# Two head groups of the probs-by-values product share one PSUM bank, and the steps of a batch behind attention are done in 2, 1, 1 and 1 pieces

**Profiler page.** The page is one execution under the profiler, slowest core; times in us unless marked ns, Lnnn a source line. Parts: engine busy times, 40 slices in busy tenths (PEclk is TensorE's granted clock), DMA queues, the critical chain, the costliest instruction groups (busy, mean ns, idle before and its releaser), DMA issues.

```text
span 616.2 us, 11885 instructions
## 1 busy us (share of the span) xinstructions
PE 510.0 (83%) x3769; PEld 215.6 (35%) x3770; DVE 446.8 (73%) x1068; ACT 410.2 (67%) x918; POOL 263.5 (43%) x534
## 2 busy tenths in 40 slices
PE   3547999889989998999899899989998834999960
PEld 1301223223222322233232223322322324999950
DVE  7689988687878787778878887888882153777650
ACT  2305888578767776787787777777777612788850
POOL 6400503235462455436355523614323142277764
PEclk9957999899999999999999999999999965999985
DMA  6445219721341152115213411531100003122200
GB/s 158 119 143 175 79 45 271 220 78 36 103 138 36 37 189 73 49 36 187 57 37 107 135 36 35 190 87 38 40 15 3 1 24 80 42 67 55 68 30 15
DMA packets 48657, 51.35 MB, mean 83 GB/s; under 512 B 8174, under 2 KB 36305, under 8 KB 48604
## 3 DMA queue, kind: packets, MB, share of 16 engines
q1 hardware_dynamic: 45756, 46.19, 25.6%
q0 software_dynamic: 2272, 4.24, 2.1%
q10 hardware_dynamic: 576, 0.27, 0.2%
HBM read 28.64 MB, written 22.00 MB: 82 GB/s over the span
## 4 chain that ended last, share of the span: by engine, by line
PE 61%; POOL 10%; DVE 9%; issue 8%; ACT 4%; DMA 4%; SPq 2%; POOLq 0%; ACTq 0%; DVEq 0%
PE ps L1269 16%; PE ps L1231 9%; PE ps L1249 7%; PE ps L1259 5%; PE ps L1487 5%; PE ps L1496 5%; DVE negm L736 4%; POOL routed L575 3%; ACT probs L1053 3%; PE ps L1343 2%; PE ps L1301 2%; DMA ks<-k_rows 2%; PE ps L1296 1%; POOL parts L517 1%; PE ps L1284 1%
## 5 line engine op out<-in xcount | busy, mean ns | idle before, releaser
L736 DVE TENSOR_REDUCE negm<-ps 128x1 f32<-128x512 f32 x480 | 312.6, 684 | 75.3 <-PE ps L1231 73.0
L1053 ACT ACTIVATE probs<-ps 128x512 f32<-128x512 f32 x512 | 278.1, 597 | 97.9 <-PE ps L1259 97.8
L1231 PE MATMUL ps<-ks,qs 64*128 64x512 bf16 x512 | 188.8, 397 | 19.9 <-DMA ks<-k_rows 12.0
L1249 PE MATMUL ps<-qs,ks 64*128 64x512 bf16 x512 | 159.7, 385 | 11.3 <-ACT probs L1053 11.3
L1259 PE MATMUL ps<-q_low,k_low 64*128 64x512 bf16 x512 | 150.9, 381 | 0.0
L1269 PE MATMUL ps<-probs,vs 128*32 128x512 f32 x1024 | 136.5, 605 | 0.0
L1231 PEld LDWEIGHTS ps<-ks,qs 64*128 64x128 bf16 x512 | 46.7, 94 | 103.6 <-DVE negm L736 43.4
L536 POOL CAST negm_p<-negm 128x16 bf16<-128x16 f32 x32 | 6.3, 195 | 135.6 <-DVE negm L736 114.7
L1163 ACT ACTIVATE rest<-ps,probs 128x128 f32<-128x128 f32 x156 | 44.9, 382 | 12.8 <-PE ps L1487 12.6
L1259 PEld LDWEIGHTS ps<-q_low,k_low 64*128 64x128 bf16 x512 | 43.9, 95 | 23.8 <-issue 0.7
L642 POOL DMA_INDIRECT out<-oT,out_number x36 | 37.4, 1038 | 15.6 <-issue 10.4
(11 more groups left out here) (176 smaller groups left out, 597.3 us busy)
## 6 DMA issues: line engine op xcount, KB each, us to landing
qs<-q_rows SPq DMA_DIRECT2D x64, 128.0 KB
ks<-k_rows SPq DMA_DIRECT2D x64, 128.0 KB
q_rows<-parts SPq DMA_DIRECT2D x14, 384.0 KB, 3.2
k_rows<-parts SPq DMA_DIRECT2D x14, 384.0 KB, 4.0
probs<-routed SPq DMA_DIRECT2D x39, 65.0 KB, 1.8
x_sb<-z SPq DMA_DIRECT2D x8, 256.0 KB, 5.5
w_sb<-w SPq DMA_DIRECT2D x1, 2048.0 KB, 9.9
q_rows<-parts SPq DMA_DIRECT2D x7, 256.0 KB, 3.5
```

What stands on the lines that cost most here:

```text
L736: V.tensor_reduce(negm[:, v % 2, i % 2, i // (2 * QB), i // 2 % QB:i // 2 % QB + 1], ps[:, max_bank(v, i), :], AX.X, ALU.max, negate=True) ...
L1053: A.activation(probs[:, GRP * (kc % 2) + head, :], ps[:, exp_bank(s, i), :], ACT.Exp, scale=SCALE)\
L1231: T.matmul(ps[:, bank, :], qs[r, g, j, P * qb:P * (qb + 1)], ks[r, g, j, :], start=True, stop=True).then_inc(sm["max_ok"], 1)
L1249: T.matmul(ps[:, exp_bank(s, i), :], ks[r, g, j, keys], qs[r, g, j, :], start=True, stop=False)
```

**Old kernel.**

| what | value |
| --- | --- |
| median of three runs | 616.23 us |
| the profiled execution's own time, its span | 618.14 us, 616.2 us |
| TensorE busy (matmuls) | 510.0 us, 83% |
| VectorE busy | 446.8 us, 73% |
| ScalarE busy | 410.2 us, 67% |
| GpSimd busy | 263.5 us, 43% |
| share of the chain that ended last: TensorE, GpSimd, VectorE | 61%, 10%, 9% |
| from 95 to 480 us: granted clock of TensorE in windows of 55 us | 0.97 to 1.00 |

**Task.**

```python
zn = (z - mu) / jnp.sqrt(var + 1e-05) * ln_w + ln_b
qkv = (zn @ W_qkv + b_qkv).reshape(b, n, 3, H, DH)
...
scores = jnp.einsum('bhqd,bhkd->bhqk', q, k) * scale
attn = jax.nn.softmax(scores, axis=-1)
msa = jnp.einsum('bhqk,bhkd->bhqd', attn, v)
out = msa_cat @ W_proj + b_proj
return z + out
...
h = jax.nn.gelu(xf @ w1e + b1e, approximate=False)
y = h @ w2e + b2e
...
x = _layernorm(x + _L0_attn_ref(x, ...), axis=-1)
x = _layernorm(x + _L0_ffn_ref(x, ...), axis=-1)
```

**Change tried.** Groups g and g+1 of a pair now write to the same PSUM bank: the values of an odd group stand 16 columns further in their block of 32 than those of an even one, with zeros elsewhere, and the products of both groups accumulate, so that the bank is copied once for two groups, and the tile holds two pairs in place of four groups. The transposes to tokens become eight per batch, four for each of two halves with one normalisation each. The transposes to channels, the projection and the residual of a batch are each done in one piece, with one copy between. The weights of the projection and the bias of the values are put in the order of the pairs ahead of the kernel. Steps of the gate and of the batch two ahead stand in other slots. After the last batch the steps are done in halves (not shown).

```diff
+CW = 16
...
-GATE_AT = {(3, 2, 0): (0, 1), (3, 2, 1): (2,), (3, 2, 2): (3,), (3, 2, 3): (4,), (3, 3, 0): (5,), (3, 3, 1): (6,),
-           (3, 3, 2): (7,)}
-PROJECT_AT = {(1, 1): 0, (1, 2): 1, (1, 3): 2, (2, 1): 3}
-TOKENS_AT = {(0, 1): 0, (0, 2): 1, (0, 3): 2, (1, 0): 3}
-RESIDUAL_AT = {(1, 2): 0, (1, 3): 1, (2, 0): 2, (2, 2): 3}
+GATE_AT = {(3, 2, 0): (0, 1), (3, 2, 1): (2, 3), (3, 2, 2): (4,), (3, 2, 3): (5,), (3, 3, 0): (6,), (3, 3, 2): (7,)}
+TOKENS_AT = {(0, 1): 0, (0, 2): 1}
+CHANNELS_AT = (0, 3)
+PROJECT_AT = (1, 1)
+RESIDUAL_AT = (1, 2, 0)
+STATS_AT = {(1, 2, 1): 0, (1, 2, 3): 1, (1, 3, 1): 2, (1, 3, 3): 3}
...
-            pool.memset(vs[:, :, :, :, DH:DH + 1], 1.0).then_inc(sm["cleared"], 1)
+            for g in range(NG):
+                one = CW * (g % 2) + DH
+                pool.memset(vs[:, g, :, :, one:one + 1], 1.0).then_inc(sm["cleared"], 1)
...
                 src = v_all[:, QB * b:QB * (b + 1), GRP * DH * g:GRP * DH * (g + 1)]
-                pool.tensor_copy(vs[:, g, :, :, 0:DH], src.rearrange("p c (j d) -> p c j d", d=DH))\
+                at = CW * (g % 2)
+                pool.tensor_copy(vs[:, g, :, :, at:at + DH], src.rearrange("p c (j d) -> p c j d", d=DH))\
                     .then_inc(sm["vs_ok"], 1)
...
-                        x1_of(b - 1, (2, 3))
...
-                        x1_of(b - 1, (0, 1))
+                        x1_of(b - 1, range(QB))
...
-            def by_head(ob, qb):
-                return ps[:, qb if is_last(ob) else MISC, :].rearrange("p (h c) -> p h c", c=HW)
-            def row_sums(ob, qb):
-                dve.wait_ge(sm["tr_ok"], QB * ob + qb + 1)
-                V.reciprocal(rec[:, qb, :], by_head(ob, qb)[:, :, DH]).then_inc(sm["rec_ok"], 1)
-            def normalise(ob, qb):
-                dve.wait_ge(sm["rec_ok"], QB * ob + qb + 1)
-                V.tensor_tensor(o_sb[:, qb, :].rearrange("p (h d) -> p h d", d=DH), by_head(ob, qb)[:, :, 0:DH],
-                                rec[:, qb, :].rearrange("p (h o) -> p h o", o=1).to_broadcast([P, H, DH]),
-                                ALU.mult).then_inc(sm["norm_ok"], 1)
-            def residual(ob, qb, y):
-                t = QB * ob + qb
-                dve.wait_ge(sm["proj_ok"], t + 1)
-                bank = 4 + qb if is_last(ob) else MISC
-                V.tensor_tensor(y[:, qb, 0:D], ps[:, bank, P:2 * P], x_sb[:, bass.ds(t, 1), :]
-                                .rearrange("p o d -> p (o d)"), ALU.add).then_inc(sm["y_ok"], 1)
+            def by_head(ob, half):
+                bank = half if is_last(ob) else MISC
+                return ps[:, bank, :].rearrange("p (h c) -> p h c", c=CW)
+            def row_sums(ob, half):
+                dve.wait_ge(sm["tr_ok"], 2 * ob + half + 1)
+                V.reciprocal(rec[:, 2 * half:2 * half + 2, :].rearrange("p t h -> p (t h)"),
+                             by_head(ob, half)[:, :, DH]).then_inc(sm["rec_ok"], 1)
+            def normalise(ob, half):
+                two = slice(2 * half, 2 * half + 2)
+                dve.wait_ge(sm["rec_ok"], 2 * ob + half + 1)
+                V.tensor_tensor(o_sb[:, two, :].rearrange("p t (h d) -> p (t h) d", d=DH),
+                                by_head(ob, half)[:, :, 0:DH],
+                                rec[:, two, :].rearrange("p t h -> p (t h)").rearrange("p (h o) -> p h o", o=1)
+                                .to_broadcast([P, 2 * H, DH]), ALU.mult).then_inc(sm["norm_ok"], 1)
+            def residual(ob):
+                dve.wait_ge(sm["proj_ok"], ob + 1)
+                V.tensor_tensor(y_sb[:, :, 0:D], ps[:, MISC, :].rearrange("p (t d) -> p t d", d=D),
+                                x_sb[:, QB * ob:QB * (ob + 1), :], ALU.add).then_inc(sm["y_ok"], 1)
...
-                if (g, kc) in RESIDUAL_AT:
-                    t = RESIDUAL_AT[g, kc]
-                    if i == 0:
-                        if t == 0:
-                            dve.wait_ge(sm["token_ok"], b)
-                            dve.wait_ge(sm["later_zb"], b if not last else b - 1)
-                        residual(b - 1, t, y_sb)
-                    if i == 2:
-                        y_stats(b - 1, t, y_sb)
+                if (g, kc, i) == RESIDUAL_AT:
+                    dve.wait_ge(sm["token_ok"], b)
+                    dve.wait_ge(sm["later_zb"], b if not last else b - 1)
+                    residual(b - 1)
+                if (g, kc, i) in STATS_AT:
+                    y_stats(b - 1, STATS_AT[g, kc, i], y_sb)
                 if (g, kc) in TOKENS_AT and i == 1:
-                    t = TOKENS_AT[g, kc]
-                    if t == 0:
-                        dve.wait_ge(sm["max_used"], MAXES * (s + 2) + 4 * kc + i + 1)
-                    row_sums(b - 1, t)
-                    normalise(b - 1, t)
+                    half = TOKENS_AT[g, kc]
+                    dve.wait_ge(sm["max_used"], MAXES * (s + 2) + 4 * kc + i + 1)
+                    row_sums(b - 1, half)
+                    normalise(b - 1, half)
...
-            def copy_pv(s, g, b=None):
-                act.wait_ge(sm["pv_ok"], QB * (s + 1))
-                if g == 0 and b is not None:
-                    act.wait_ge(sm["tr_ok"], QB * b)
-                A.activation(oT[:, g, :], ps[:, 6, :], ACT.Copy).then_inc(sm["pv_copied"], 1)
+            def copy_pv(n):
+                act.wait_ge(sm["pv_ok"], 2 * QB * (n + 1))
+                if n >= 2:
+                    act.wait_ge(sm["tr_ok"], 2 * (n // 2))
+                A.activation(oT[:, n % 2, :], ps[:, 6, :], ACT.Copy).then_inc(sm["pv_copied"], 1)
             def copy_mrow(v):
                 act.wait_ge(sm["mT_ok"], v + 1)
                 A.activation(mrow[:, :], ps[0:MROW, MISC, 0:P], ACT.Copy).then_inc(sm["mrow_ok"], 1)
-            def copy_oT(ob, qb):
-                act.wait_ge(sm["oT_ok"], QB * ob + qb + 1)
-                bank, oT_ = (4 + qb, x1T[:, P * qb:P * (qb + 1)]) if is_last(ob) else (MISC, oT_sb[:, :])
-                A.activation(oT_, ps[:, bank, 0:P], ACT.Copy).then_inc(sm["oT_copied"], 1)
+            def copy_oT(ob):
+                act.wait_ge(sm["oT_ok"], ob + 1)
+                if ob > 0:
+                    act.wait_ge(sm["logits_ok"], ob)
+                A.activation(x1T[:, :], ps[:, MISC, :], ACT.Copy).then_inc(sm["oT_copied"], 1)
...
-                        if kc == 1 and not (first and g == 0):
-                            copy_pv(s - 1, (g - 1) % NG, None if first else b)
+                        if kc == 1 and g % 2 == 0 and s > 0:
+                            copy_pv(s // 2 - 1)
                         if kc == 1 and not (last and g == NG - 1):
                             act.wait_ge(mrow_in[g], MROWS * (b + 1))
                             copy_mrow(s + 1)
                         exps(s, kc, 0)
                         exps(s, kc, 1)
                         if not first:
-                            if (g, kc) in PROJECT_AT:
-                                copy_oT(b - 1, PROJECT_AT[g, kc])
+                            if (g, kc) == CHANNELS_AT:
+                                copy_oT(b - 1)
                             if (g, kc) == (3, 1):
                                 copy_x1T(b - 1)
                         if later:
+                            if (g, kc) == (2, 1):
+                                later_znT(b)
                             if (g, kc) == (2, 2):
-                                later_znT(b)
+                                later_copy(b, 0, first)
                             if (g, kc) == (2, 3):
-                                later_copy(b, 0, first)
+                                later_copy(b, 1, first)
                             if (g, kc) == (3, 0):
-                                later_copy(b, 1, first)
-                            if (g, kc) == (3, 2):
                                 later_values(b)
...
             def pv(s, g, kc):
                 if kc == 0:
                     pe.wait_ge(sm["vs_ok"], s + 1)
-                    if not (isinstance(s, int) and s == 0):
-                        pe.wait_ge(sm["pv_copied"], s)
+                    if g % 2 == 0 and s > 0:
+                        pe.wait_ge(sm["pv_copied"], s // 2)
                 pe.wait_ge(sm["exp_ok"], MAXES * s + GRP * (kc + 1))
                 for j in range(GRP):
                     last = T.matmul(ps[HW * j:HW * (j + 1), 6, :], vs[:, g, kc, j, :],
-                                    probs[:, GRP * (kc % 2) + j, :], start=(kc == 0), stop=(kc == QB - 1))
+                                    probs[:, GRP * (kc % 2) + j, :], start=(kc == 0 and g % 2 == 0),
+                                    stop=(kc == QB - 1 and g % 2 == 1))
                 last.then_inc(sm["pv_ok"], 1)
...
-            def to_tokens(ob, qb):
-                pe.wait_ge(sm["pv_copied"], NG * (ob + 1))
-                if qb > 0 and not is_last(ob):
-                    pe.wait_ge(sm["norm_ok"], QB * ob + qb)
-                bank = qb if is_last(ob) else MISC
```

(170 more changed lines are left out.)

**Estimate beforehand.** TensorE was taken to set the pace mid-attention, 55 us per batch; savings of 1.2, 1.0 and 2.2 us make 4.4 per batch, about 31 us over seven batches. Half, 16 us, was counted: 600 us, range 589 to 611.

**After the run.** New time over old: 0.9707, so faster.

The changed kernel takes 598.25 us (four runs, 596.28 to 599.73), before 616.05 us: 17.8 us less, a ratio of 0.9707 with an interval of 0.9672 to 0.9743. The execution that was profiled took 596.28 us; its span is 594.4 us, against 616.2 us before.

A forecast was written before the change was run, and what follows sets the result against it.

The forecast's parts named there:

- Waits for the residual and the one-hot, 2.2 us per batch, go: TensorE's queue: waits for the residual (7.8 + 2.2 us) and the one-hot (3.4 us) in six batches go, 2.2 us per batch.
- Lone transposes and projections cost more than four in a row, 1.0 us per batch comes back: TensorE: transposes to channels and projections, 0.31 and 0.24 us each alone, 0.15 in a row, give about 1.0 us per batch.
- Eight fewer transposes to tokens give 1.2 us per batch: TensorE's queue: 8 of 16 transposes to tokens per batch leave, at 0.15 us each, 1.2 us per batch.
- In emptied slots VectorE takes over the pace, and half of the gain is lost: Slots without extra work: TensorE needs 2.5 us, VectorE's four maxima 2.74, so half of the 31 us, 16 us, is counted.
- Nothing certain from the tail: The tail of the kernel: the forecast counted on no gain there.
- The other side, longer chains that hold up the row transpose: Combined bank's chains delay the maxima's row transpose, clumped vector work stalls maxima by 0.5 us: 620 us; chance of slower 0.08.

**Why the prediction was right in its time and wrong in some of its steps.**

The main cause of the 17.8 us is that channels, projection and residual of a batch are done in one piece, and, for the smaller part, that the steps of the gate and of the batch two ahead stand in other slots. With these alone, and the 16 transposes and four copies of each batch left as they were, the kernel took 598.02 us, against 598.25 us with the whole change and 616 us before. The shared bank alone, with everything else as before, took 614.82 us, 0.8 us less than before. In what follows, a group is the part of a batch from one row transpose of the maxima to the next on TensorE; each batch has four.

- *Waits for the residual and the one-hot, 2.2 us per batch, go.* Nearly right in size, and the core of the gain. Before, each of the four pieces went through the one PSUM bank, so the next transpose to channels, or that of the later batch, stopped TensorE's queue until VectorE had added the residual: 0.64, 0.64 and 0.55 us in batch 2. In one piece that wait is zero. The wait for the one-hot only fell, from 3.4 to 1.5 us in six batches; one for the logits, 2.2 us, which the prediction left out, went to zero. With the steps of the gate and of the batch two ahead put back into their old slots, batches 2 to 6 took 2.0 us more in the trace and the kernel 601.52 us.
- *Lone transposes and projections cost more than four in a row, 1.0 us per batch comes back.* Right in sum, by luck, as its parts were misread. The rows count 48 instructions of projection in six batches, eight per batch for four projections, so the 0.24 us that the prediction took for one projection is half of one, and the 0.15 us that it set against it is that of a transpose. By the gaps in the queue a lone transpose held it for 0.24 to 0.26 us, as against 0.15 in a row, and a lone projection for 0.41 to 0.43, as against 0.27 in a row: 0.4 and 0.6 us per batch. No run here separates this term from the waits above: both go when the pieces become one.
- *Eight fewer transposes to tokens give 1.2 us per batch.* This step failed. They stand in the first group of a batch, which took 13.65 us in batch 2 before and 13.59 after, and over batches 2 to 6 grew by 1.6 us. Two things swallowed the term. The first is that an emptied slot doesn't shrink by what was taken out (see the next step): where nothing waits for GpSimd, in batch 7, the shared bank alone shortened the first group from 12.55 to 12.03 us, by 0.52 us and not 1.2, and the whole change only to 12.28, as its four transposes to channels now stand in that group too. The second is GpSimd, which sets the group's end in batches 2 to 6 of the changed kernel. It works in order: it issues four scatters, waits for the last one to land, writes the next token numbers, and only then splits the maxima that TensorE's row transpose needs. GpSimd's timeline of the changed kernel in batch 2 shows the wait of 3.21 us, and its end at 172.28 (172.06 + 0.22) sets TensorE's row transpose at 172.42:

```profile
166.62 0.95 POOL L581 DMA_INDIRECT routed<-y_sb,slot  x1 [0.30 <-issue]
167.61 0.26 POOL L587 TENSOR_SCALAR token<-token 128x4 f32<-128x4 f32 x1
171.09 0.19 POOL L592 CAST y_sb<-token 128x4 int32<-128x4 f32 x1 [3.21 <-DMA routed<-y_sb,slot]
171.23 0.19 POOL L542 CAST negm_p<-negm 128x16 bf16<-128x16 f32 x1
...
172.06 0.22 POOL L548 TENSOR_TENSOR negm_p<-negm_r,negm_p 128x16 bf16<-128x16 f32 x1
```

  With that one wait moved behind the split, the changed kernel took 589.74 us and the first group 12.29. With eight transposes added to those of the changed kernel, four more in each of their two slots, the first group of batch 2 took 13.70 us and the kernel 599.57 us, 1.3 us more than without; with the wait moved as well, the first group took 13.17 us and the kernel 598.13 us, 8.4 us more than with the wait moved alone. That the transposes cost more once GpSimd is out of the way is shown; the sizes are less sure, as the scatters landed earlier in some executions than in others, and as only 5.3 us lie in the first groups of batches 2 to 7 by the traces. In these rows about 3.5 us pass from the end of the last scatter's instruction (167.57) to the step that it releases (171.09), and in batch 7 of the same kernel 1.4 us. The Trainium skill (DMA: Bandwidth & Descriptors, section "Anatomy of one DMA — SWDGE (gpsimd) path") puts a transfer's fixed cost at about 2 us, most of it the confirmation that the last byte has landed. The trace shows such a wait, of 1.4 to 3.8 us in this kernel, so it isn't constant here; its parts the trace doesn't show.
- *In emptied slots VectorE takes over the pace, and half of the gain is lost.* An emptied slot does run slower than TensorE's 2.5 us (a slot of 3.09 us less the 0.59 us of its four transposes), but it isn't VectorE that holds it. Without other work the last slot of the first group lasts 2.83 us (167.29 to 170.12). In it VectorE waits 0.39 us for TensorE and then does its four maxima in 2.49 us, as each starts before the one ahead of it has ended; the prediction's 2.74 us adds up their durations. TensorE waits 0.26 us for ScalarE's exponentials, whose PSUM banks its next scores need:

```profile
167.29 1.07 PE L1286 MATMUL ps<-probs,vs 128*32 128x512 f32 x8
...
169.59 0.39 PE L1266 MATMUL ps<-qs,ks 64*128 64x512 bf16 x1 [0.26 <-ACT probs L1062]
...
170.12 1.06 PE L1286 MATMUL ps<-probs,vs 128*32 128x512 f32 x8
```

```profile
168.78 2.49 DVE L739 TENSOR_REDUCE negm<-ps 128x1 f32<-128x512 f32 x4 [0.39 <-PE ps L1248]
```

  In the second group of batch 2 the slots take 2.84, 3.03 and 2.83 us. The first and the last have the same wait of about 0.25 us for exponentials; the middle one has the residual in one piece, 682 ns on VectorE, among its maxima, and takes about 0.2 us longer. TensorE's waits for exponentials rose from 7.1 to 12.7 us in about six batches, so nearly 1 us per batch was given back there. No run here changes the exponentials or their banks, so this cause is read from the traces alone.
- *Nothing certain from the tail.* Right: from the last batch's final products to its ranks 17.0 us became 16.6, and from there to the first expert 12.0 became 11.7.
- *The other side, longer chains that hold up the row transpose.* The row transpose never waits for the chain's bank in the changed kernel: where it waits, it waits for GpSimd. The clumped work of VectorE, counted at 0.5 us in that case for a slower kernel, cost the 0.2 us above.

The predicted 600 us met the 598.25 because the share given back was guessed at about the right size, one half. That was luck to this extent: what gave it back was mostly the term of the transposes and the waits for exponentials, and not VectorE's pace, which the prediction had named.

**What to carry to other kernels.**

Before counting work taken from a queue, read what ends last at the next point where the engines meet, group by group. In this kernel eight transposes fewer were worth 0.52 us in a group where TensorE waited for no other engine at its end, and nothing where GpSimd's chain already set that point (13.65 us before, 13.62 with the shared bank alone). Where several small steps take turns in one PSUM bank, look at the round trips as well as at the work, as each stops the whole in-order queue: here the waits for the residual that went were 1.7 us per batch (10.0 us in six batches), the shorter rows of instructions about 1.0. And a wait for a scatter to land, placed ahead of a small step that TensorE needs, can be moved behind it with a small edit, which took 8.5 us off this kernel.

**What was not expected of the hardware.**

In a row of f32 instructions of this size the first one holds TensorE's queue longer than each further one. A lone transpose held the next matmul back for 0.24 to 0.26 us, four in a row for 0.59 and eight for 1.02, so each further one cost 0.11 us. A projection is two instructions: alone it held the queue for 0.41 to 0.43 us, and four in a row, eight instructions, for 1.09, again 0.11 us for each further instruction. The busy time of 16 transposes of different blocks in a row, behind the last batch of the kernel before, fits this (0.66 us for four, 1.09 for eight, 1.94 for these 16).
